# New orders of work on all five engines of a two-layer graph attention kernel

**Trace summary.** How to read it: one execution, slowest core, us unless ns; L and a number is a source line. 1 busy time by engine, 2 the same in 40 slices (tenths; PEclk the granted TensorE clock), 3 DMA queues, 4 the chain that set the end, 5 groups by cost and what they waited for, 6 DMA issues and landing times.

```text
span 2331.1 us, 86096 instructions
## 1 busy us (share of the span) xinstructions
PE 2136.1 (92%) x23808; PEld 1926.8 (83%) x23808; DVE 1876.7 (81%) x8451; ACT 1844.8 (79%) x7688; POOL 1558.9 (67%) x2188
## 2 busy tenths in 40 slices
PE   5899999999999999999999999999999999999973
PEld 5888888888888888888888888888888888888852
DVE  4688888888888888888888888888888888888763
ACT  5578888888888788788788788888888888887764
POOL 5666766776676776676676676676676676676652
PEclk9999999999999999999999999999999999999976
DMA  5255454454554554554554554544544544544443
GB/s 145 72 135 131 131 140 125 131 140 128 128 143 126 129 142 123 133 140 121 137 138 120 140 134 122 143 131 122 142 131 126 138 130 129 134 130 122 123 104 79
DMA packets 234654, 299.36 MB, mean 128 GB/s; under 512 B 26704, under 2 KB 226384, under 8 KB 234576
## 3 DMA queue, kind: packets, MB, share of 16 engines
q1 hardware_dynamic: 234576, 298.43, 49.4%
HBM read 46.67 MB, written 25.17 MB: 31 GB/s over the span
## 4 chain that ended last, share of the span: by engine, by line
PE 44%; issue 18%; ACT 15%; DVE 11%; POOL 8%; DMA 1%; ACTq 1%; DVEq 1%; POOLq 0%; SPq 0%
ACT prob L586 13%; PE r_bank L365 11%; PE r_bank L367 9%; PE r_bank L366 9%; PE s_bank L415 7%; DVE neg_s L697 5%; PE r_bank L431 4%; POOL flip L914 3%; PE r_bank L348 2%; DVE neg_max L697 2%; PE r_bank L358 1%; PE r_bank L443 1%; DVE y L763 1%; POOL rstd L863 1%; ACT o1T L558 1%
## 5 line engine op out<-in xcount | busy, mean ns | idle before, releaser
L586 ACT ACTIVATE prob<-neg_s,neg_max 128x128 f32<-128x128 f32 x3072 | 1192.1, 393 | 205.6 <-DVE neg_max L697 205.0
L697 DVE CUSTOM_DVE_ANT_0 neg_s<-s_bank,bias 128x128 f32<-128x128 f32 x3072 | 670.3, 286 | 145.8 <-PE s_bank L415 116.0
L586 ACT ACTIVATION_READ_ACCUMULATOR prob<-neg_s,neg_max 128x1 f32 x3072 | 589.9, 192 | 0.0
L932 POOL TENSOR_TENSOR prob<-prob,inv_sum 128x512 f32<-128x512 f32 x384 | 389.3, 1043 | 15.5 <-DVE inv_sum L785 11.7
L914 POOL TENSOR_TENSOR flip<-neg_s 128x768 f32<-128x768 f32 x128 | 234.7, 1834 | 194.4 <-DVE neg_max L697 138.2
L365 PE MATMUL r_bank<-x1T_hi,w_hi 128*128 128x256 f32 x1152 | 358.2, 311 | 2.9 <-ACT k0T L547 1.6
L365 PE MATMUL r_bank<-xT_hi,w_hi 128*128 128x256 f32 x1152 | 351.4, 305 | 9.3 <-DVE xT_lo L719 9.3
L367 PE MATMUL r_bank<-xT_hi,w_lo 128*128 128x256 f32 x1152 | 327.3, 284 | 0.0
L366 PE MATMUL r_bank<-xT_lo,w_hi 128*128 128x256 f32 x1152 | 326.4, 283 | 0.0
L366 PE MATMUL r_bank<-x1T_lo,w_hi 128*128 128x256 f32 x1152 | 325.9, 283 | 0.0
L367 PE MATMUL r_bank<-x1T_hi,w_lo 128*128 128x256 f32 x1152 | 325.1, 282 | 0.0
(11 more groups left out here) (75 smaller groups left out, 5316.4 us busy)
## 6 DMA issues: line engine op xcount, KB each, us to landing
prob0T<-flip SPq DMA_DIRECT2D x512, 192.0 KB, 3.5
prob1T<-stage SPq DMA_DIRECT2D x512, 192.0 KB, 3.7
x_in<-in_x_dram SPq DMA_DIRECT2D x128, 192.0 KB, 3.2
x_late<-x SPq DMA_DIRECT2D x64, 384.0 KB, 2.6
out_dram<-y SPq DMA_DIRECT2D x128, 192.0 KB, 2.3
adj<-in_adj_dram SPq DMA_DIRECT2D x256, 64.0 KB, 2.3
stage<-in_L_gnn_Wv_dram SPq DMA_DIRECT2D x2, 576.0 KB, 4.2
stage<-in_L_gnn_Wq_dram SPq DMA_DIRECT2D x2, 576.0 KB, 5.3
```

The costliest lines, as they stand in the source:

```text
L586: act.activation(prob[layer][:, h, :], neg_s[layer][:, h, :], ACT.Exp, bias=neg_max[layer][:, h:h + 1], scale=-1.0, accum_out=row_sum[laye ...
L697: dve.tensor_tensor_reduce(neg_s[layer][:, h, :], s_bank[b][:, (h // HC) * N:(h // HC + 1) * N], bias[layer][q.parity][:, g, :], -1.0, BIG ...
L932: pool.tensor_tensor(prob[0][:, hs, :], prob[0][:, hs, :], inv_sum0[:, hs].unsqueeze(2).to_broadcast([P, HC, N]), ALU.mult).then_inc(probn ...
```

**Timings so far.**

| what | value |
|---|---|
| median of 3 runs | 2331.73 us (2331.39 to 2332.79) |
| profiled execution, its own time | 2332.92 us |
| span of the profiled execution | 2331.1 us |
| mean granted TensorE clock | 0.982 of full |
| PE busy | 2136.1 us (92%) |
| PEld busy | 1926.8 us (83%) |
| DVE busy | 1876.7 us (81%) |
| ACT busy | 1844.8 us (79%) |
| POOL busy | 1558.9 us (67%) |
| DMA queue with the data | 298.43 MB, 49.4% of 16 engines |

**Computes.**

```python
# x: (128 graphs, 128 nodes, 384), adj: (128, 128, 128)
def layer0(x, adj):      # 12 heads of 32
    q, k = x @ Wq.T, x @ Wk.T
    v = x @ Wv.T + bv
    scores = q k^T * 384**-0.5 + (adj + adj)     # per head
    scores = where(any(scores != 0, axis=-1), scores, -inf)
    p = nan_to_num(softmax(scores))
    return (p v) @ Wo.T + bo
def layer1(x, adj):
    q, k, v = x @ Wq + bq, x @ Wk + bk, x @ Wv + bv
    scores = q k^T / sqrt(32) + beta * adj       # per head
    scores = where(adj > 0, scores, -9e15)
    return softmax(scores) v
x = layernorm(x + layer0(x, adj))
x = layernorm(x + layer1(x, adj))
```

**Change tried.** Every engine's `body` gets a new order of the same work. The stages of a pair are spread over bodies differently, the ring of PSUM banks follows the new order of PE, and the loop takes two bodies more, with two fewer unrolled ones. The biases are made for one graph at a time instead of for both, with waits to match (`mask1` is half as large). x and adj of a pair are loaded one body ahead instead of three. The seven weights no longer share two places of staging: five of them land in buffers that the attention uses later, and the first users of these buffers wait until the weight's low part is made. The splitting of weights into parts is moved ahead of the bodies (three weights) and to the end of the first body (four).

```diff
-LOOP_N = PAIRS - 3 - LOOP_FROM
+LOOP_N = PAIRS - 1 - LOOP_FROM
...
-RING_USERS = (["xt0", "xt1", "v1_1", "g1_3", "pv0_1", "g1_4", "g1_5", "wo_1",
-               "g0_0", "pv1_0", "g0_1", "ot_0", "g0_2", "v0_0", "x1t0", "x1t1"]
-              + ["g0_3", "v0_1", "pv0_0", "g1_0", "g0_4", "wo_0", "g0_5", "pv1_1",
-                 "g1_1", "ot_1", "g1_2", "v1_0"])
+RING_USERS = ["pv0_0", "ot_0", "g1_0", "v0_1", "g1_1", "v1_0", "g1_2", "pv1_1",
+              "xt0", "wo_0", "v1_1", "xt1", "ot_1", "pv0_1", "g1_3", "g0_0",
+              "g1_4", "g0_1", "g0_2", "wo_1", "g0_3", "g0_4", "g1_5", "g0_5",
+              "pv1_0", "x1t0", "x1t1", "v0_0"]
...
+        flat = [stage[:, 0:C * D], stage[:, C * D:NS * C * D]] + [t.rearrange("p a b -> p (a b)")[:, 0:C * D] for t in (
+            neg_s[1][:], prob[1][:], probT[1][:].rearrange("p i h b -> p i (h b)"),
+            probT[0][:].rearrange("p i h b -> p i (h b)"), prob[0][:])]
+        w_stage = [t.rearrange("p (c o) -> p c o", c=C) for t in flat]
...
-                if i >= NS:
-                    sp.wait_ge(w_lo_done[i - NS], 1)
-                sp.dma_start(w_stage[i % NS], wts[i].rearrange("(c p) o -> p c o", p=P)
+                sp.dma_start(w_stage[i], wts[i].rearrange("(c p) o -> p c o", p=P)
                              ).then_inc(w_loaded[i], 16)
...
+                m4, m3, m1, p1 = (n.plus(-4), n.plus(-3), n.plus(-1), n.plus(1))
+
+                keep_x1(m3)
+                if not is_peeled(r, off, -1):
+                    load_x(p1)
+                spread_probs(0, m1, 1)
+                store(m4, 0)
+                if not is_peeled(r, off, -1):
+                    load_adj0(p1)
+                spread_probs(1, m3, 0)
                 spread_probs(0, n, 0)
-                spread_probs(1, n.plus(-3), 1)
-                load_x(n.plus(3))
-                load_adj0(n.plus(3))
-                load_adj1(n.plus(-1))
-                store(n.plus(-3), 0)
-                spread_probs(0, n, 1)
-                spread_probs(1, n.plus(-2), 0)
+                load_adj1(m1)
+                store(m4, 1)
+                spread_probs(1, m3, 1)
...
-                nxt, prev, prev2, prev3 = n.plus(1), n.plus(-1), n.plus(-2), n.plus(-3)
+                m4, m3, m2, m1, p1 = (n.plus(-4), n.plus(-3), n.plus(-2), n.plus(-1), n.plus(1))
 
                 scores(0, n, 0, r)
-                transpose_x(nxt, 0, r)
-                transpose_x(nxt, 1, r)
-                project_v(1, prev2, 1, r)
-                project_qk(1, prev2, 3, r)
-                attend(0, prev, 1, r)
-                project_qk(1, prev2, 4, r)
-                scores(1, prev3, 1, r)
-                project_qk(1, prev2, 5, r)
-                project_out0(prev, 1, r)
-                project_qk(0, nxt, 0, r)
-                attend(1, prev3, 0, r)
-                project_qk(0, nxt, 1, r)
-                transpose_out1(prev3, 0, r)
-                project_qk(0, nxt, 2, r)
-                project_v(0, nxt, 0, r)
-                transpose_x1(prev, 0, r)
-                transpose_x1(prev, 1, r)
-
+                attend(0, m1, 0, r)
+                transpose_out1(m4, 0, r)
+                project_qk(1, m2, 0, r)
+                project_v(0, n, 1, r)
+                project_qk(1, m2, 1, r)
+                project_v(1, m2, 0, r)
+                project_qk(1, m2, 2, r)
+                attend(1, m4, 1, r)
+                scores(1, m3, 1, r)
+                transpose_x(p1, 0, r)
+                project_out0(m1, 0, r)
+                project_v(1, m2, 1, r)
+                transpose_x(p1, 1, r)
                 scores(0, n, 1, r)
-                project_qk(0, nxt, 3, r)
-                project_v(0, nxt, 1, r)
-                attend(0, n, 0, r)
-                project_qk(1, prev, 0, r)
-                scores(1, prev2, 0, r)
-                project_qk(0, nxt, 4, r)
-                project_out0(n, 0, r)
-                project_qk(0, nxt, 5, r)
-                attend(1, prev3, 1, r)
-                project_qk(1, prev, 1, r)
-                transpose_out1(prev3, 1, r)
-                project_qk(1, prev, 2, r)
-                project_v(1, prev, 0, r)
+                transpose_out1(m4, 1, r)
+                attend(0, m1, 1, r)
+                project_qk(1, m2, 3, r)
+                project_qk(0, p1, 0, r)
+                project_qk(1, m2, 4, r)
+                project_qk(0, p1, 1, r)
+                project_qk(0, p1, 2, r)
+                project_out0(m1, 1, r)
+                project_qk(0, p1, 3, r)
+                project_qk(0, p1, 4, r)
+                project_qk(1, m2, 5, r)
+                project_qk(0, p1, 5, r)
+                scores(1, m2, 0, r)
+                attend(1, m3, 0, r)
+                transpose_x1(m1, 0, r)
+                transpose_x1(m1, 1, r)
+                project_v(0, p1, 0, r)
...
+
+                exps(0, m1, 1, 10, 12)
+                exps(1, m3, 0, 0, 2)
+                high_o0T(m1, 0)
+                exps(1, m3, 0, 2, 6)
+                qk_out(1, m2, 0, r)
+                exps(1, m3, 0, 6, 12)
+                qk_out(1, m2, 1, r)
+                exps(0, n, 0, 0, 4)
+                qk_out(1, m2, 2, r)
+                norm_apply1(m4, 0)
+                exps(0, n, 0, 4, 8)
+                high_xT(p1, 0)
+                out1T_out(m4, 1)
+                exps(0, n, 0, 8, 10)
+                high_xT(p1, 1)
+                exps(1, m3, 1, 0, 2)
+                exps(0, n, 0, 10, 12)
+                exps(1, m3, 1, 2, 6)
+                high_o0T(m1, 1)
+                exps(1, m3, 1, 6, 8)
+                qk_out(1, m2, 3, r)
+                exps(1, m3, 1, 8, 10)
+                qk_out(0, p1, 0, r)
+                qk_out(0, p1, 1, r)
+                qk_out(0, p1, 2, r)
+                qk_out(1, m2, 4, r)
+                norm_apply0(m1, 0)
+                exps(1, m3, 1, 10, 12)
+                exps(0, n, 1, 0, 4)
+                qk_out(0, p1, 3, r)
+                qk_out(0, p1, 4, r)
+                qk_out(1, m2, 5, r)
+                exps(0, n, 1, 4, 6)
+                norm_apply0(m1, 1)
+                exps(0, n, 1, 6, 8)
+                qk_out(0, p1, 5, r)
+                norm_apply1(m4, 1)
+                high_x1T(m1, 0)
+                high_x1T(m1, 1)
+                out1T_out(m3, 0)
+                exps(0, n, 1, 8, 10)
                 if is_peeled(r, off, -1):
+                    high_weights(WO0, WQ1, WK1, WV1)
+
+            high_weights(WV0, WQ0, WK0)
...
-                                dve.wait_ge(bias0_done, q.count(1, 1, 1))
+                                dve.wait_ge(bias0_done, q.count(1, g, 1))
                                 dve.wait_ge(absmax_steps, q.count(2, g, 0))
                                 dve.wait_ge(fold_steps, q.count(2, g, 0))
                             else:
-                                dve.wait_ge(bias1_steps, q.count(3, 1, 3))
+                                if is_peeled(q.r, q.off, 0):
+                                    dve.wait_ge(w_lo_done[WK0], 1)
+                                dve.wait_ge(bias1_steps, q.count(3, g, 3))
...
-                nxt, prev, prev2, prev3, prev4 = (n.plus(d) for d in (1, -1, -2, -3, -4))
-
-                if is_peeled(r, off, -1):
-                    low_weights(WV0, WQ0)
+                m4, m3, m2, m1, p1 = (n.plus(-4), n.plus(-3), n.plus(-2), n.plus(-1), n.plus(1))
+
+                values_out(0, n, 0)
+                low_x1T(m2, 1)
+                abs_max(m1, 1)
+                inverse_sums0(m1, 1)
+                attention_out1(m4, 0)
+                low_o0T(m1, 0)
                 negate(0, n, 0, (0, 1, 2, 3))
-                low_xT(nxt, 0)
-                low_xT(nxt, 1)
-                if is_peeled(r, off, -1):
-                    low_weights(WK0)
-                values_out(1, prev2, 1)
-                norm_input1(prev4, 1)
-                low_o0T(prev, 1)
+                flip_probs(0, m1, 1)
+                values_out(0, n, 1)
+                norm_input1(m4, 0)
+                values_out(1, m2, 0)
+                flip_probs(1, m3, 0)
+                negate(1, m3, 1, (0, 1, 2, 3))
+                inverse_sums1(m3, 0)
+                low_xT(p1, 0)
+                add_residual0(m1, 0)
+                low_xT(p1, 1)
+                values_out(1, m2, 1)
+                attention_out1(m4, 1)
+                norm_input0(m1, 0)
                 abs_max(n, 0)
                 inverse_sums0(n, 0)
-                negate(1, prev3, 1, (0, 1, 2, 3))
-                add_residual0(prev, 1)
-                norm_input0(prev, 1)
+                low_o0T(m1, 1)
+                negate(0, n, 1, (0, 1, 2, 3))
                 flip_probs(0, n, 0)
-                inverse_sums1(prev3, 1)
-                flip_probs(1, prev3, 1)
-                attention_out1(prev3, 0)
-                values_out(0, nxt, 0)
-
-                negate(0, n, 1, (0, 1, 2, 3))
-                low_x1T(prev, 0)
-                low_x1T(prev, 1)
```

(123 more changed lines are left out.)

35 lines of the change are left out of this document (1 added, 34 removed).

**After the run.** Change in run time: -6.8%.

The changed kernel takes 2174.31 us (median of 4 runs, 2171.53 to 2177.08) against 2332.26 us before (4 runs, 2331.39 to 2333.68): a ratio of 0.9322, 95% interval 0.9306 to 0.9338, 158 us less. The profiled execution has a span of 2172.6 us.

A forecast was written before the change was run, and what follows sets the result against it. The prediction took PE to bound the steady part, with only idle time to gain: 64 pairs x 33.8 us + 108 us of filling and draining = 2271 us, range 2237 to 2335.

The forecast's parts named there:

- Direction: Whole kernel: faster by over 0.2%, chance 0.76; within 0.2%, 0.06; slower by over 0.2%, 0.18.
- In the steady part the kernel is bound by PE: Steady part before: PE busy 66.51 of 70 us at full clock, with only idle time to gain, 1.73 us a pair.
- All three waits are matters of order: PE's waits at second x1 transpose, attention product and output transpose: 1.6 us a pair, from order, not work.
- A little over half of the idle time goes, 0.95 us a pair: Steady part, PE: of 1.73 us idle a pair about 0.95 goes, giving 33.8 us a pair.
- The wait that was feared: First layer-1 projection waits for x1's low part: up to a microsecond expected; some 2.5 us a pair late would give 2383 us.
- The floor is 33.04 us a pair: Steady part: 34.77 us a pair less 1.73 of PE idle time, every engine's work staying as it was.
- the idle term: Steady part: predicted cut in PE's idle time, about 0.95 us of 1.73 a pair.
- Filling and draining, 108 us: Start and end of the kernel: 106 us before, about 108 after; no staging waits for weights, but layer 1 later.

**Why the prediction was wrong.**

**The cause of the measured gain.** The gain, 158 us or 2.44 us a pair, is 1.44 us of idle time and 1.00 us of busy time of PE. The kernel before ran at the pace of loops of waits through POOL, ACT, PE and DVE, 34.6 to 34.8 us a pair, and not at the pace of PE, although PE was busy for 95% of the steady part. The new orders hold no such loop noticeably above the work of PE (0.3 us of idle time a pair are left), which now sets the pace at 32.3 us a pair, and they also make that work shorter. The loops are shown by three runs that changed the kernel before. Taking away its two largest waits of PE with two moves on DVE left the time at 2336.0 us, and the idle time came back as a wait of 1.75 us for ACT; of that time some 17 us, by an estimate from its pairs, are drops of the granted clock behind that wait and not the loop. Taking 0.4 us a pair off PE's busy time, by putting score products behind attention products, made it slower, 2354.0 us. Moving 2.7 us of residual and bias work on POOL out of an unbroken stretch of 13 us into an idle one, on top of the DVE moves, brought it to 2272.7 us: a pair became 0.9 us shorter, PE's wait 0.9 us shorter, and the clock no longer dropped. The shorter work of PE is shown by busy time over four kernels: it moved with the number of groups of short products a pair, by about 0.2 us a group.

**Direction: right.** The new order does remove idle time of PE, and the kernel is faster.

**"In the steady part the kernel is bound by PE": wrong.** With PE's two largest waits taken away, or with 0.4 us a pair of its work taken away, the kernel before did not get faster.

**"All three waits are matters of order": right, but only for the orders together.** The prediction read each wait as a slip at one place. The waits were where the slack of the loop showed, and moved when they were mended one by one. The page of the profile before hinted at it: in the chain of waits PE had only 44%, with ACT, DVE and POOL at 34% together, where the changed kernel shows 74% for PE.

**"A little over half of the idle time goes, 0.95 us a pair": mis-sized.** It was 1.44 us a pair of 1.73. The wait that was feared, of the first layer-1 projection for the low part of the second x1 transpose, was found where it was expected, but at 7.8 us over 1600 us of time: under 0.2 us a pair, not up to one.

**"The floor is 33.04 us a pair": the step that failed most.** The prediction took PE's busy time as fixed because the matmuls are the same. Measured: 32.04. Busy time holds the time lost at switches between projections and short products, about 0.2 us for each group of short products, and the new order has 4 groups a pair where there were 10. Other orders of PE show the same: with two groups fewer in the kernel before, busy time was 0.4 us a pair lower; with four more in the changed kernel 0.8 higher; with one more the time at the borders rose by 0.18. This term alone, 1.0 x 64 = 64 us, puts the time below the stated floor of 64 x 33.04 + 108 = 2223 us; with the idle term, 0.49 x 64 = 31 us, it explains 95 us of the 97 by which the forecast of 2271 us was too high. "Perfetto Trace Analysis" of the Trainium skill, section Identifying the Most-Contended Engine, says that the busy share of matmuls is no good measure of an engine's distance from its limit. This trace agrees: busy time fell by 1.0 us a pair without one matmul fewer.

**Filling and draining, 108 us: right in sum**, 103 measured. The filling itself got slower: PE was busy for 63.4 us of the first 100 against 71.1 before. The draining made up for it: PE was busy for 61.4 us of the last 104, against 52.1.

**What stays open.** The repaired kernel of before, with DVE, POOL and PE moves, stands at 2264.7 us. The 90 us from there to the changed kernel were not taken apart by runs. From the starts of PE's launches, it takes 33.5 us a pair, with 1.07 us of idle time and 8 groups of short products, against 32.3, 0.32 and 4. Of the named changes, making the biases graph by graph was tested alone: with them made for both graphs at once, the changed kernel took 2182.6 us, 8 more. The move on POOL was not run without the DVE moves, so what it alone gives in the kernel before is open; there the fold of the scores was waiting for DVE and not for POOL's stretch. The weights' own places were not tested by themselves; their part can only lie in the filling, which did not get shorter.

**What to carry to other kernels.**

An engine busy for 95% is not shown to set the pace. Look at its share of the chain that ended last. Here that was 44% of the span where the busy share was 92%, a loop through other engines set the pace, and mending the waits of the busy engine one by one only moved them. Look then for the longest unbroken stretch on an engine with much idle time elsewhere, and for what in it could stand in that idle time: here 2.7 us moved on POOL gave 0.9 us a pair, once the moves on DVE were in. When a move gathers the idle time of PE in one longer wait, look at the granted clock behind it too. And before taking the busy time of PE as a floor, compare the distances of starts inside a run of like matmuls with those at its borders.

**What the runs showed that was not expected.**

In the changed kernel, four operations of PE moved by one or two places, with their ring banks, cost 186 us of 2174 (8.6%), more than the whole gain; 0.8 of the 3.1 us a pair are four more groups of short products, the rest is idle time of PE. A ring whose banks follow the order of the producer ties that order to the order in which the other engines read.

A border between projection matmuls and scores or attention products costs PE about 0.1 us on each side (ahead 0.21 us instead of 0.12 at 256 columns and 0.27 instead of 0.18 at 384, behind 0.23 instead of 0.12), without an idle record.

In the kernel with the two moves on DVE, where PE has one wait of 1.8 us a pair, the granted clock fell to half, the level of 1.2 GHz, behind that wait in eleven pairs, and each of these pairs took 1.5 us longer. With the same idle time split over waits of at most 0.9 us, in the kernel before, the clock stayed full through the steady part. It stayed full too in the kernel with the two PE moves, with 2.5 us of idle time a pair in waits of at most 1.0 us.
